# Attention sums leave PSUM by ScalarE, tile by tile, and the signs of a block's second and third unit move

### Which function is being tuned?

```python
Wh = x @ W.T
norms = norm(Wh, axis=1, keepdims=True)
sim = Wh @ Wh.T / (norms * norms.T + 1e-8)
alpha = softmax(where((adj > 0) | eye(N), sim, -inf), axis=1)
x = layernorm(x + alpha @ Wh)
mask = (adj > 0)
agg = mask @ x / maximum(sum(mask, axis=1), 1)
out = concat([x @ W_self + b_self, agg @ W_nb + b_nb]) @ W_comb + b_comb
x = layernorm(x + relu(out))
```

### What was edited?

ScalarE copies a block's sums from PSUM to a new SBUF tile `sums`, one 128-row tile at a time, as soon as TensorE has finished that tile; TensorE's next block waits for these copies. So that tiles finish one after the other, a block's first and last unit are computed tile by tile. VectorE reads `sums` two units later than it read `out_ps`, and moments and normalisation follow in the next units. The last block is still read from PSUM. The signs of the adjacency, one quarter per unit before, now come as `ROW_SHARE` says: none in a block's second and third unit, two in its fourth and ninth; the number per block and the block's 6 quarters ahead stay.

```diff
--- before.py
+++ after.py
@@ -24,9 +24,15 @@
 PROLOGUE = 4 * SUB
 
 
+ROW_SHARE = (1, 0, 0, 2, 1, 1, 1, 1, 2, 1, 1, 1, 1, 1, 1, 1)
+
+
 def quarters_until(n):
 
-    return min(PROLOGUE + n + min(AHEAD, AHEAD * n // UPS), 4 * NT)
+    if n <= UPS:
+        return PROLOGUE + n + AHEAD * n // UPS
+    rows, units = n // UPS, n % UPS
+    return min(PROLOGUE + AHEAD + UPS * rows + sum(ROW_SHARE[:units]), 4 * NT)
 
 
 EPS_SIM = 1e-8
@@ -80,6 +86,7 @@
         norm2 = sb("norm2", [P, NT], f32)
         rnorm = sb("rnorm", [P, SUB], f32)
         mixed = sb("mixed", [P, SUB, D], f32)
+        sums = sb("sums", [P, SUB, D + 1], f32)
         minus_half = sb("minus_half", [P, SUB], f32)
         plus_half = sb("plus_half", [P, 1], f32)
         big = sb("big", [P, 4], f32)
@@ -169,8 +176,9 @@
         kept_done = {b: sem(f"kept_done{b}") for b in range(1, NS)}
         mirror_ready = {b: sem(f"mirror_ready{b}") for b in range(NS - 1)}
         unpacked, diag_done = sem("unpacked"), sem("diag_done")
-        sims, exps, highs, lows, masked, attended = (
-            sem("sims"), sem("exps"), sem("highs"), sem("lows"), sem("masked"), sem("attended"))
+        sims, exps, highs, lows, masked, attended, tile_summed, mixed_done = (
+            sem("sims"), sem("exps"), sem("highs"), sem("lows"), sem("masked"), sem("attended"),
+            sem("tile_summed"), sem("mixed_done"))
         rs_done, rs_scaled, attn_read = sem("rsum_done"), sem("rsum_scaled"), sem("attn_read")
         st_done, parts_done, var_done, rstd_done = (
             sem("stats_done"), sem("moment_parts"), sem("variance_done"), sem("rstd_done"))
@@ -520,21 +528,24 @@
                 pe.wait_ge(masked, n + 1)
                 if s == 0 and isinstance(c, int) and c == 0:
                     pe.wait_ge(vl_done, values_split(k))
-                for kk in range(2):
-                    jb = NC * (2 * pair_of(k) + kk) + c
-                    row = values[:, ds(jb, 1), :].rearrange("p o w -> p (o w)")
-                    for t in range(SUB):
-                        if first and kk == 0 and s > 0:
-
-                            pe.wait_ge(attn_read, SUB * (s - 1) + t + 1)
-                        hi = Ph[:, k, kk, t * P:(t + 1) * P]
-                        lo = Pl[:, k, kk, t * P:(t + 1) * P]
-                        nc.tensor.matmul(out_ps[:, t, 0:D + 1], hi, row[:, 0:D + 1],
-                                         start=first and kk == 0, stop=False, skip_group_check=True)
-                        nc.tensor.matmul(out_ps[:, t, 0:D], hi, row[:, LOW:LOW + D],
-                                         start=False, stop=False, skip_group_check=True)
-                        last = nc.tensor.matmul(out_ps[:, t, 0:D + 1], lo, row[:, 0:D + 1],
-                                                start=False, stop=end and kk == 1, skip_group_check=True)
+                rows = [values[:, NC * (2 * pair_of(k) + kk) + c, :] for kk in range(2)]
+                in_turn = [(kk, t) for kk in range(2) for t in range(SUB)]
+                by_row = [(kk, t) for t in range(SUB) for kk in range(2)]
+                for kk, t in by_row if first or end else in_turn:
+                    row = rows[kk]
+                    if first and kk == 0 and s > 0:
+
+                        pe.wait_ge(attn_read, SUB * (s - 1) + t + 1)
+                    hi = Ph[:, k, kk, t * P:(t + 1) * P]
+                    lo = Pl[:, k, kk, t * P:(t + 1) * P]
+                    nc.tensor.matmul(out_ps[:, t, 0:D + 1], hi, row[:, 0:D + 1],
+                                     start=first and kk == 0, stop=False, skip_group_check=True)
+                    nc.tensor.matmul(out_ps[:, t, 0:D], hi, row[:, LOW:LOW + D],
+                                     start=False, stop=False, skip_group_check=True)
+                    last = nc.tensor.matmul(out_ps[:, t, 0:D + 1], lo, row[:, 0:D + 1],
+                                            start=False, stop=end and kk == 1, skip_group_check=True)
+                    if end and kk == 1 and t < SUB - 1:
+                        last.then_inc(tile_summed, 1)
                 last.then_inc(attended, 1)
 
             def attend_behind(s, c, q):
@@ -747,9 +758,21 @@
                 nc.scalar.copy(exps_split[:, k % 2, kks[0]:2, :, 0, :].rearrange("p k t n -> p (k t) n"),
                                z.rearrange("p (t n) -> p t n", n=P)).then_inc(highs, 1)
 
+            def copy_sums(s):
+
+                since(act, mixed_done, SUB * s)
+                for t in range(SUB):
+                    if t < SUB - 1:
+                        act.wait_ge(tile_summed, (SUB - 1) * s + t + 1)
+                    else:
+                        act.wait_ge(attended, UPS * (s + 1))
+                    nc.scalar.copy(sums[:, t, :], out_ps[:, t, 0:D + 1]).then_inc(attn_read, 1)
+
             def iteration(s, c):
                 for k in range(UNITS):
                     unit_exps(s, c, k)
+                    if s > 0 and c == 0 and k == LEAD - 1:
+                        copy_sums(s - 1)
                     if s == 0 and c == 0 and k + 1 < UNITS:
                         high_values(k + 1)
                     for tile, q in quarters_packed(s, c, k):
@@ -987,18 +1010,21 @@
 
             def read_attention(s):
 
-                dve.wait_ge(attended, UPS * (s + 1))
+                if s < NS - 1:
+                    dve.wait_ge(attn_read, SUB * (s + 1))
+                else:
+                    dve.wait_ge(attended, UPS * NS)
+                source = sums if s < NS - 1 else out_ps
                 dve.wait_ge(x_in, 16 * NC)
-                since(dve, attn_read, SUB * s)
+                since(dve, mixed_done, SUB * s)
                 since(dve, ln_done, s)
-                nc.vector.reciprocal(rsum[:], out_ps[:, :, D]).then_inc(rs_done, 1)
+                nc.vector.reciprocal(rsum[:], source[:, :, D]).then_inc(rs_done, 1)
                 dve.wait_ge(rs_done, s + 1)
                 nc.vector.tensor_scalar(rsum[:], rsum[:], big[:, 3:4], None, ALU.mult).then_inc(rs_scaled, 1)
                 dve.wait_ge(rs_scaled, s + 1)
                 for t in range(SUB):
-                    row = X[:, ds(SUB * s + t, 1), :].rearrange("p o d -> p (o d)")
-                    nc.vector.scalar_tensor_tensor(mixed[:, t, :], out_ps[:, t, 0:D], rsum[:, t:t + 1], row,
-                                                   ALU.mult, ALU.add).then_inc(attn_read, 1)
+                    nc.vector.scalar_tensor_tensor(mixed[:, t, :], source[:, t, 0:D], rsum[:, t:t + 1],
+                                                   X[:, SUB * s + t, :], ALU.mult, ALU.add).then_inc(mixed_done, 1)
 
             def moments_of(tiles, at):
 
@@ -1045,12 +1071,12 @@
 
                     for tile in tiles_finished(s, c, k):
                         pack_row(tile)
-                    if finish and s > 0 and k == LEAD - 2:
+                    if s > 0 and (c, k) == (0, UNITS - 1):
                         read_attention(s - 1)
-                    if finish and s > 0 and k == UNITS - 2:
-                        dve.wait_ge(attn_read, SUB * s)
+                    if s > 0 and (c, k) == (1, 0):
+                        dve.wait_ge(mixed_done, SUB * s)
                         moments_of(mixed_tile, s - 1)
-                    if finish and s > 0 and k == UNITS - 1:
+                    if s > 0 and (c, k) == (1, 1):
                         normalise(x_tile(s - 1), mixed_tile, s - 1)
                     if finish and s == 0 and k + 1 < UNITS:
                         low_values(k + 1)
@@ -1113,7 +1139,7 @@
             unpack_late(0, 0)
 
             read_attention(NS - 1)
-            dve.wait_ge(attn_read, SUB * NS)
+            dve.wait_ge(mixed_done, SUB * NS)
             moments_of(mixed_tile, NS - 1)
             unpack_late(0, 1, range(BITS // 2))
             normalise(x_tile(NS - 1), mixed_tile, NS - 1)
```

### Where does the old version spend its time?

One profiled execution on the slowest core, in us unless ns is written; L12 is line 12 of the kernel. 1 busy time (PEld: TensorE's weight loads), 2 busy tenths in 40 slices (PEclk: granted clock), 3 DMA queues, 4 the chain that ended last, 5 costly groups with the idle time before them and its releaser, 6 DMA issues.

```text
span 934.7 us, 16234 instructions
## 1 busy us (share of the span) xinstructions
PE 864.4 (92%) x5830; PEld 575.0 (62%) x5830; DVE 617.6 (66%) x1638; ACT 376.3 (40%) x536; POOL 29.0 (3%) x43
## 2 busy tenths in 40 slices
PE   6877998999999999989969869899999999999995
PEld 5763655666667667767747657787455555555553
DVE  2777755786697687687686587788655464465454
ACT  3988666656656566554544443022101001101101
POOL 1110000000000000000000000000000000000000
PEclk9998999999999999999989979999999999999998
DMA  7753989887779889989999999965000000000000
GB/s 238 235 184 74 243 265 284 240 218 201 200 199 223 219 216 243 245 204 223 225 228 230 231 239 225 159 128 110 1 1 22 23 0 22 22 0 22 22 22 22
DMA packets 219787, 142.77 MB, mean 153 GB/s; under 512 B 132304, under 2 KB 203344, under 8 KB 219728
## 3 DMA queue, kind: packets, MB, share of 16 engines
q1 hardware_dynamic: 217664, 140.54, 59.7%
q10 hardware_dynamic: 2064, 1.44, 0.5%
HBM read 76.94 MB, written 33.55 MB: 118 GB/s over the span
## 4 chain that ended last, share of the span: by engine, by line
issue 89%; ACT 5%; DMA 2%; PE 2%; DVE 1%; POOL 0%; POOLq 0%; DVEq 0%
DMA adj_in<-in_adj_dram 2%; ACT edges L698 2%; ACT similar L688 1%; ACT square_junk L680 1%; PE ps L443 1%; ACT X L683 1%; PE ps L509 0%; DMA Ph<-in_L_gnn_W_dram 0%; ACT values L724 0%; PE ps L490 0%; POOL rstd L407 0%; ACT ps L738 0%; PE ps L493 0%; PE ps L432 0%; PE ps L417 0%
## 5 line engine op out<-in xcount | busy, mean ns | idle before, releaser
L532 PE MATMUL ps<-values,Ph 128*128 128x257 f16 x1024 | 281.7, 275 | 28.0 <-DVE mixed L1000 24.6
L534 PE MATMUL ps<-values,Ph 128*128 128x256 f16 x1024 | 282.5, 276 | 0.0
L536 PE MATMUL ps<-values,Pl 128*128 128x257 f16 x1024 | 280.8, 274 | 0.0
L577 PE MATMUL ps<-mask,values 128*128 128x512 f16 x1024 | 224.9, 379 | 1.0 <-DVE mask L877 1.0
L509 PE MATMUL ps<-similar 128*128 128x512 f16 x864 | 204.7, 386 | 12.2 <-DVE exps_split L959 10.1
L698 ACT ACTIVATE edges<-adj_in,minus_half 128x1024 uint8<-128x1024 int32 x128 | 147.4, 1155 | 107.6 <-DMA adj_in<-in_adj_dram 107.4
L577 PEld LDWEIGHTS ps<-mask,values 128*128 128x128 f16 (+1 forms) x1024 | 99.6, 98 | 117.3 <-issue 1.1
L877 DVE TENSOR_SCALAR mask<-words 128x512 uint16<-128x512 uint16 (+1 forms) x512 | 126.7, 288 | 51.7 <-PE ps L577 50.9
L509 PEld LDWEIGHTS ps<-similar 128*128 128x128 f16 x864 | 85.0, 99 | 104.2 <-DVE exps_split L959 12.7
L959 DVE TENSOR_TENSOR exps_split<-ps,exps_split 128x1024 f16<-128x1024 f32 (+1 forms) x80 | 89.2, 1116 | 89.3 <-ACT exps_split L747 88.6
L532 PEld LDWEIGHTS ps<-values,Ph 128*128 128x128 f16 x1024 | 99.6, 97 | 55.2 <-issue 23.1
(11 more groups left out here) (109 smaller groups left out, 537.4 us busy)
## 6 DMA issues: line engine op xcount, KB each, us to landing
adj_in<-in_adj_dram SPq DMA_DIRECT2D x128, 512.0 KB, 4.7
kept_exps<-exps_split SPq DMA_DIRECT2D x112, 256.0 KB, 4.4
X<-in_x_dram SPq DMA_DIRECT2D x4, 1024.0 KB, 7.5
out_dram<-similar SPq DMA_DIRECT2D x8, 512.0 KB, 2.9
exps_split<-in_x_dram SPq DMA_DIRECT2D x4, 512.0 KB, 4.4
mirror_in<-in_x_dram SPq DMA_DIRECT2D x4, 512.0 KB, 6.0
mirror_in<-kept_exps SPq DMA_TRANSPOSE x112, 4.7
mixed<-in_L_gnn_W_comb_dram ACTq DMA_DIRECT2D x1, 512.0 KB, 9.8
```

What stands on the lines that cost most here:

```text
L532: nc.tensor.matmul(out_ps[:, t, 0:D + 1], hi, row[:, 0:D + 1], start=first and kk == 0, stop=False, skip_group_check=True)
L534: nc.tensor.matmul(out_ps[:, t, 0:D], hi, row[:, LOW:LOW + D], start=False, stop=False, skip_group_check=True)
L536: last = nc.tensor.matmul(out_ps[:, t, 0:D + 1], lo, row[:, 0:D + 1], start=False, stop=end and kk == 1, skip_group_check=True)
L577: last = nc.tensor.matmul(ps[:, k, :], x1s[:, ds(jb, 1), at:at + P].rearrange("p o n -> p (o n)"), mask16[:, b, :], start=first and b == 0 ...
```

### How fast was the old version?

| | us |
|---|---|
| time, median of 3 runs (lowest, highest) | 936.87 (936.8, 941.49) |
| profiled execution: its own time / its span | 936.49 / 934.7 |
| TensorE busy (matmul) | 864.4 (92%) |
| VectorE busy | 617.6 (66%) |
| ScalarE busy | 376.3 (40%) |
| attention matmuls of TensorE | 91 to 651 us of the span |

### Did it help?

New time over old: 1.0051, so slower.

| | us |
|---|---|
| changed kernel, median of 20 runs (lowest, highest) | 944.0 (938.87, 949.97) |
| kernel before, median of 20 runs (lowest, highest) | 940.2 (936.8, 943.4) |
| ratio, 95% interval | 1.0051 (1.0034 to 1.0067) |
| profiled execution of the changed kernel: its own time / its span | 948.48 / 946.7 |
| TensorE / VectorE / ScalarE busy | 869.8 / 617.3 / 384.7 |

The change makes the kernel half a per cent slower. The profiled execution is one of the slowest of the 20, and that of the kernel before (936.49 us) is as fast as its fastest, so absolute times of the two traces differ by more (12.0 us of span) than the medians do (3.8). The kernel before was run again beside every set of experiments, with medians of 941.95 to 945.45 us; a ratio is always to the runs of its own set.

The account below looks back on a forecast made before the run. TensorE was taken to bound 91 to 651 us, its block-start waits partly recoverable. Terms 2 + 2.5 + 3 + 3 + 2 + 4 = 16.5 us, taken as 15 for DMA, gave 922 us, range 911 to 932.

Parts of the forecast that it names:

- TensorE waits 24.6 us at the starts of seven blocks, and ScalarE's copies can take most of it away: Block starts: TensorE waits for VectorE to read PSUM sums; ScalarE's copies, about 0.45 us each, hide behind 0.66 us of matmuls.
- The removed waits shorten the kernel by 16.5 us, less 1.5 for DMA near saturation: Starts of blocks 1 to 7 plus clock: 16.5 us won, taken as 15 because DMA nears saturation in blocks 4 to 6.
- what comes back: Block 5: third unit's transposes issue only at 471.6, so 1 to 2 us return of 4.6 saved; block 6 alike.
- The forecast's 12.5 us at block starts, without the clock: Block starts: terms 2 (blocks 1 to 3), 2.5 (block 4), 3 (block 5), 3 (block 6) and 2 us (block 7).
- The signs' new places: Block 5 start: with the next sign gone, the copy follows the exponentials at once; restart near 472.8, 4.6 us earlier.
- The clock gives back about 2 us at each of blocks 5 and 6: After the long stalls at blocks 5 and 6: clock, 0.50 after the long stall, gives back 4 us of the sum.
- The way to the other side: ScalarE waits in order, signs and exponentials slip about 1 us a block, DMA-bound blocks pass it on: near 942; slower 0.04.

### Why was the prediction wrong?

It forecast 922 us, against 940.2 measured before; measured was a rise of 3.8 us in the median, 0.5% (ratio 1.0051, 1.0034 to 1.0067). A block below is one of the eight stretches of the attention, 512 destination rows each, numbered 0 to 7; masks are VectorE's multiplications of the exponentials with the adjacency mask, for which TensorE waits.

- **TensorE waits 24.6 us at the starts of seven blocks, and ScalarE's copies can take most of it away: right.** The time between the last attention matmul of a block and the first of the next fell from 27.0 to 9.7 us in total. A copy took 0.38 us (median) where 0.45 was estimated, less than the 0.66 us between tiles. At block 5 the forecast had the copies follow a sign that waits for its adjacency load, which would shorten TensorE's wait of 8.1 us by 4.6; the wait became 4.4 us shorter (3.7 left).
- **The removed waits shorten the kernel by 16.5 us, less 1.5 for DMA near saturation: this step failed.** It let 1 to 2 us come back inside block 5 and the like in block 6, and 1.5 us for DMA, and counted the rest as won. In the later blocks the wait at the start was what let the masks get ahead of TensorE: from the end of a unit's masks (a unit is a sixteenth of a block) to TensorE's first matmul with them there were 7.6 and 9.7 us in the first two units of block 5 and 6.6 and 10.8 in those of block 6, and 0.1 and 0.8 us in their last. This lead was used up. TensorE ran no faster than the masks over a block, so what it no longer waited at the start it waited inside: waits for masked exponentials rose from 3.4 to 23.2 us, and blocks 5 to 7 grew from 174.5 to 184.9 us. At the starts 17.3 us went, and TensorE's idle time over the attention still rose from 34.7 to 39.2 us. The term that was mis-sized is what comes back: TensorE's lead of about one unit and the DMA share of 0.94 to 1.24 were given 1.5 us, and the masks' waits alone rose by 19.8.
- **The main cause is that two supplies pace the masks, and both had to be named.** The adjacency matrix, loaded for the next block, and the transposing loads of mirrored exponentials (those kept from earlier blocks) both hold the masks back. With the adjacency loads cut to a sixteenth of their bytes the change won 12.0 us by block 7 and lost 4.9 in it; with the mirror loads made plain copies block 7 was equal (46.2 and 46.3 us), but blocks 5 and 6 lost 6.8. So blocks 5 and 6 go with the adjacency and block 7 with the mirror loads, while in block 4 relieving either took TensorE's 5.8 us of idle time to nothing. With both, the attention was 13.7 us shorter, the kernel 10.4 us faster (905.57 to 895.21 us), and TensorE had no wait left in it. The forecast's 12.5 us at block starts, without the clock, was of this size. Lightening the loads also takes traffic off the DMA engines, so these runs show the supplies to be the limit, and not which part of a load is.
- **The signs' new places were taken as help for the copies and priced at nothing against it: wrong.** Put alone into the kernel before, they made it 0.94% slower (1.0060 to 1.0129); the copies alone left it unchanged (1.0007, 0.9984 to 1.0030). With both, 1.0051, above the interval of the copies alone. From the 39th to the last quarter ScalarE's signs took 399.2 us before and 407.8 after. So the gain is cancelled by the two supplies, and what is left of a loss goes with the sign schedule; these ratios come from different sets of runs, each with its own runs of the kernel before. The new places did help the copies a little, as meant: TensorE waited 3.7 and 1.9 us at the starts of blocks 5 and 6, and 4.8 and 3.6 with the old places of the signs.
- **The clock gives back about 2 us at each of blocks 5 and 6: not shown.** The granted clock over block 5 rose from 0.94 to 0.95, over block 6 from 0.95 to 0.97. Shorter idle spells replaced the two of 8.1 and 7.1 us, and with them TensorE's busy time in the two blocks went up by 0.9 us, not down.
- **The way to the other side was named in part:** ScalarE waiting for the last sums or for adjacency, signs that slip and DMA-bound blocks that pass it on, with 942 us; the measured 944.0 lies near. Signs did slip, but by their own new places; ScalarE's waits for sums were 7.2 us in all, and with the copies alone the time did not change. Being slower at all got a chance of 0.04, though the profile of the kernel before had 107.4 us of ScalarE's waits for adjacency and 38.7 us of VectorE's for mirror loads.

The *Trainium skill* says in *DMA: Bandwidth & Descriptors*, section *Anatomy of one DMA — SWDGE (gpsimd) path*, that "DMA engines do not wait on semaphores": the wait happens at the issuing sequencer before dispatch. The code here issues adjacency loads, which wait for signs, and mirror loads from one such sequencer, and the trace agrees in that a mirror load of block 5 was issued at 471.6 us, behind the adjacency load at 471.2 that had waited for the sign ended at 471.2 (the queue of SyncE, kernel before; the second line is two loads):

```profile
471.20 0.33 SPq L272 DMA_DIRECT2D adj_in<-in_adj_dram  x1
471.63 3.66 SPq L314 DMA_TRANSPOSE mirror_in<-kept_exps  x2
```

How much of the loss comes by that order, and how much by the bytes, no run separates.

The *Trainium skill*, *Perfetto Trace Analysis*, section *Optimization Strategies*, advises to optimize the engines that block the critical path when the matmul engine idles. This case agrees only with a second look: the engine that ended the wait (VectorE's read, 24.6 us) was the blocker at the starts of blocks 1 to 4, and from block 5 on the path was mostly that of the masks.

Two things are not settled. The first attention matmul came at 96.1 to 97.2 us in four of five profiled kernels with the copies and at 91.6 in the fifth; in six without them it came at 90.2 to 95.2. The instructions up to there are the same, and allocating the new tile alone left it at 91.8 (ratio 1.0019, 0.9994 to 1.0043). Whether the change makes the start slower, or the start varies, would need more profiles; it matters, as 5 us are more than the whole loss of 3.8. The copies alone had the late start too (96.8 us) and no loss in the median. And how the moved signs slow the adjacency stream was not taken apart.

### What carries over to other kernels?

Before a wait is counted as gain, look at what the waiting engine's supplier does meanwhile and how far ahead it is at the end of the stage: a lead of 8 us after the wait that is 0.1 us at the stage's end says that the supplier sets the pace and the wait is worth little or nothing. To test a fix that "did nothing", relieve the suspected supplies in both versions, each alone and then together; here each alone left the two versions about 2 us apart, once one way and once the other, and both together showed 10.4. An even spacing of loads through a two-buffer loop is itself a resource: with none in two of a block's sixteen units and two in two others, the same loads cost 0.9% more time.

### What did the runs show of the hardware?

- A ScalarE copy of 128 x 257 fp32 from PSUM to SBUF took 0.35 to 0.42 us (median 0.38); four in a row took 1.21 us.
- Replacing the 112 transposing loads of 256 KB by plain ones of the same bytes made the kernel 2.9% faster (0.9711, 0.9679 to 0.9742), although their median time from issue to landing was 4.7 us against 5.0 plain. What else differed is SyncE's time to issue one (1.25 us transposing, 0.41 plain, medians) and the kernel's DMA packets (219787 and 160652).
- The same start-up varied by 5.0 us between six profiled kernels without the copies (first attention matmul at 90.2 to 95.2 us) and by 5.6 between five with them (91.6 to 97.2 us).
